# Row shift of the second layer's scores as four rows of the stacked operand, brought by DMA

## The edit

In the second layer `move_shifts` now runs as in the third; the scores have depth 100 and the selector matmuls are gone. ScalarE's copy to `shift_t` waits for the earlier batch's moves.

```diff
-        shift_moved = signal("shift_moved", 0, 0, 64)
+        shift_moved = signal("shift_moved", 0, 64, 64)
...
-                if L == 2 and m is not None:
-                    move_shifts(2, slot, m)
+                if L > 0 and m is not None:
+                    move_shifts(L, slot, m)
                 if n is not None:
                     for part, ready in ((0, kh_ready), (1, kl_ready)):
                         store_parts(L, n, part, khl, ready, k_d[L], KN[L])
...
                 act.wait_ge(shift_t_made.sem, shift_t_made.at(L, m))
-                if L == 2:
+                if L > 0:
                     act.wait_ge(shift_moved.sem, shift_moved.at(L, m - 1))
...
-                depth = SHIFTED if L == 2 else STACK
+                depth = SHIFTED if L > 0 else STACK
...
-            def masked(u):
+            def masked(u, last=False):
                 return mm(score[0:S2, u % 2, :].rearrange("p (a q) -> p a q", a=2), identb[0:S2, 0:S2],
-                          mask_k[0:S2, :].unsqueeze(1).to_broadcast([S2, 2, S]), start=False, stop=False)
+                          mask_k[0:S2, :].unsqueeze(1).to_broadcast([S2, 2, S]), start=False, stop=last)
...
-                if L < 2:
-                    pe.wait_ge(shift_t_ready.sem, shift_t_ready.at(L, m))
+                if L == 0:
+                    pe.wait_ge(shift_t_ready.sem, shift_t_ready.at(0, m))
                 else:
-                    pe.wait_ge(shift_moved.sem, shift_moved.at(2, m))
+                    pe.wait_ge(shift_moved.sem, shift_moved.at(L, m))
...
                         ins = stacked(L, slot, u)
                         if L == 1:
-                            masked(u)
-                            ins = shifted(u)
+                            ins = masked(u, last=True)
                         ins.then_inc(scores_made.sem, 1)
```

## The computation

```python
logits = jnp.einsum('bhqd,bhkd->bhqk', q, k) / jnp.sqrt(jnp.asarray(dh, q.dtype))
neg = (1.0 - mask.astype(q.dtype)) * -1000000000.0
logits = logits + neg[:, None, :, :]
attn = jax.nn.softmax(logits, axis=-1)
attn = attn * group_prob[:, None, :, :]
out = jnp.einsum('bhqk,bhkd->bhqd', attn, v)
```

## The kernel as it stood

| | |
|---|---|
| time, median of 3 runs | 3159.67 us (3156.82 to 3160.73) |
| span of the profiled execution | 3154.9 us |
| PE / PEld / DVE / ACT / POOL busy | 89% / 69% / 64% / 40% / 33% |
| chain that ended last | PE 71%, DVE 13%, issue 8%, DMA 3% |
| 1400 to 1800 us (second layer): PE busy, granted clock, DMA share | 378.16 us of 400, 1.00, 0.77 |
| one step of the second layer | 23.1 us (row maxima start at 1495.75 and 1518.88) |
| first matmul of `probabilities` in that step | 1505.92 us |

### One profiled run, no edit

The page is one execution under the profiler, slowest core; times in us unless marked ns, Lnnn a source line. Parts: engine busy times, 40 slices in busy tenths (PEclk is TensorE's granted clock), DMA queues, the critical chain, the costliest instruction groups (busy, mean ns, idle before and its releaser), DMA issues.

```text
span 3154.9 us, 64464 instructions
## 1 busy us (share of the span) xinstructions
PE 2821.8 (89%) x20232; PEld 2180.5 (69%) x20232; DVE 2009.6 (64%) x4414; ACT 1268.7 (40%) x2724; POOL 1037.1 (33%) x1173
## 2 busy tenths in 40 slices
PE   2899998999999957999999995899999999999998
PEld 2677777777777746776777764676676766767665
DVE  4656666566566526777777775566666665666665
ACT  1333333333333313333343432355554555554554
POOL 2234334334343244444444441122222222222221
PEclk8999999999999979999999998899999999999999
DMA  5554544544545217777777773455444555444552
GB/s 142 109 102 99 108 92 107 104 98 102 97 98 110 56 48 149 163 160 163 160 159 166 159 156 93 85 103 99 98 91 90 99 98 102 87 94 95 100 100 52
DMA packets 351646, 346.31 MB, mean 110 GB/s; under 512 B 119944, under 2 KB 328992, under 8 KB 351456
## 3 DMA queue, kind: packets, MB, share of 16 engines
q1 hardware_dynamic: 318576, 251.58, 43.3%
q0 software_dynamic: 30192, 92.05, 10.4%
q10 hardware_dynamic: 2816, 1.89, 0.2%
HBM read 219.55 MB, written 124.78 MB: 109 GB/s over the span
## 4 chain that ended last, share of the span: by engine, by line
PE 71%; DVE 13%; issue 8%; DMA 3%; ACT 2%; SPq 2%; POOL 1%; DVEq 0%; ACTq 0%; POOLq 0%
PE score L1099 24%; PE dense L1099 19%; PE work L1099 15%; PE o_ps L1099 9%; DVE top L857 6%; DVE qhl L832 2%; DMA k_stack<-k_d 2%; PE work L1111 1%; PE dense L1333 1%; SPq L417 1%; DVE score L879 1%; PE work L1225 1%; DVE xn L824 1%; ACT probs L660 1%; ACT att_n L720 1%
## 5 line engine op out<-in xcount | busy, mean ns | idle before, releaser
L660 ACT ACTIVATE probs<-score 120x512 f32<-120x512 f32 (+1 forms) x1024 | 601.6, 599 | 807.9 <-PE score L1099 799.6
L857 DVE TENSOR_REDUCE top<-score 128x4 f32<-128x480 f32 (+1 forms) x1024 | 660.6, 669 | 396.3 <-PE score L1099 387.8
L1099 PE MATMUL score<-k_stack,q_stack 96*128 96x240 f32 (+1 forms) x1536 | 485.4, 390 | 31.7 <-DVE top L857 20.8
L1099 PE MATMUL dense<-parts_w,turned_parts 128*128 128x512 f32 (+1 forms) x1920 | 496.0, 378 | 0.5 <-DVE att L901 0.5
L1099 PE MATMUL score<-q_stack,k_stack 96*120 96x256 f32 (+1 forms) x2048 | 443.6, 304 | 2.1 <-DMA q_stack<-shift_t 1.0
L1099 PEld LDWEIGHTS score<-q_stack,k_stack 96*120 96x120 f32 (+1 forms) x2048 | 319.3, 186 | 141.7 <-issue 78.6
L879 DVE TENSOR_SCALAR score<-score 120x512 f32<-120x512 f32 x256 | 175.5, 697 | 328.3 <-PE score L1099 328.2
L1099 PEld LDWEIGHTS score<-k_stack,q_stack 96*128 96x128 f32 x1536 | 297.8, 195 | 108.1 <-DVE top L857 63.8
L1099 PEld LDWEIGHTS dense<-parts_w,turned_parts 128*128 128x128 f32 x1920 | 327.0, 190 | 57.9 <-issue 13.0
L1099 PE MATMUL dense<-turned_parts,parts_w 128*128 128x256 f32 x2304 | 314.3, 287 | 7.5 <-POOL turned_parts L511 7.5
L1099 PEld LDWEIGHTS dense<-turned_parts,parts_w 128*128 128x128 f32 x2304 | 294.1, 192 | 9.8 <-issue 4.2
(11 more groups left out here) (161 smaller groups left out, 4521.4 us busy)
## 6 DMA issues: line engine op xcount, KB each, us to landing
q_stack<-q_d SPq DMA_DIRECT2D x576, 128.0 KB, 4.7
q_d<-qhl SPq DMA_DIRECT2D x192, 256.0 KB, 2.2
k_stack<-k_d SPq DMA_DIRECT2D x192, 128.0 KB, 7.2
k_stack<-k_d SPq DMA_DIRECT2D x384, 60.0 KB, 5.8
x_d<-y SPq DMA_DIRECT2D x64, 256.0 KB, 2.2
x_in<-x_d POOLq DMA_DIRECT2D x64, 256.0 KB, 5.7
x_res<-x_d POOLq DMA_DIRECT2D x64, 256.0 KB, 4.5
k_d<-khl SPq DMA_DIRECT2D x64, 256.0 KB, 2.3
```

Source lines behind the costliest of these rows:

```text
L660: act.activation(probs[0:KQ[L], u % NPR, :], score[0:KQ[L], u % 2, :], ACT.Exp, scale=SCALE)\
L857: dve.tensor_reduce(top[:, t, heads * j:heads * (j + 1)], score[:, u % 2, 0:heads * keys].rearrange("p (h k) -> p h k", h=heads), AX.X, AL ...
L1099: return pe.matmul(dst, lhs, rhs, start=start, stop=stop, skip_group_check=True)
```

## Expected

It took the second layer's stack loads, delayed behind the moves in SyncE's queue, as the larger loop: about 3.1 us times 32 steps, about 100 us, giving 3258 us, range 3215 to 3290 us.

## On the chip

Change in run time: +4.2%.

| | before | after |
|---|---|---|
| time | 3160.2 us (3156.8 to 3166.9) | 3292.1 us (3289.7 to 3294.7) |
| ratio to before | | 1.0423, 95% interval 1.0409 to 1.0437 |
| profiled execution's span | 3154.9 us | 3288.8 us |
| 1400 to 1800 us, all in the second layer: PE busy, granted clock | 378.2 us, 1.00 | 325.7 us, 0.89 |

The kernel is slower by 131.9 us, which is 4.1 us for each of the 32 steps of the second layer. The forecast was 3258 us with a range up to 3290 us: the direction came out, the size fell outside. Times of before in the rounds of the experiments vary from 3152.4 to 3157.7 us, so experiments are compared by their ratios.

A forecast was written before the change was run, and what follows sets the result against it.

The forecast's parts named there:

- The wait for the moves: Second layer, before the first scores: TensorE waits 4.2 us a step for four small DMAs, arriving at about 1510.1.
- The saving: Second layer's score section: two selector matmuls per unit removed, 0.26 us a unit, 2.1 us a step, 66 us over 32 steps.
- TensorE's loop: Second layer, TensorE's own order: 4.2 us of waiting less 2.1 us of matmuls, +2.1 us a step.
- Which loop sets the end: Second layer: the larger loop, stack loads behind the moves in SyncE's queue, sets the step, about 3.1 us times 32.
- The load path as a cost: SyncE's queue, second layer: moves ahead of the k stores shift stack loads 3.6 us later; a step grows 3 to 3.6 us.
- The floor for the TensorE loop, +67 us: Second layer: if stack loads land faster than now, TensorE's loop alone still adds 67 us, giving 3227 us.
- The best case of the other side, 3094 us: Second layer: moves land almost at once, loads have slack, latency wholly hidden, giving 3094 us; chance of faster 0.06.
- the wrong loop: SyncE's queue in the second layer, with stack loads behind the moves: about 3.1 us a step.
- the right one: TensorE's order in the second layer, waiting for the moves: +2.1 us a step.

## Looking back

### Why the prediction was wrong

The main cause of the slowdown is that TensorE must wait for four small DMAs (the moves) between the turned shifts and its first score matmul, with nothing to do meanwhile. The gap grew from 0.41 to 4.43 us in the step that was looked at, and by 4.2 us in the mean of all steps. The matmul saving that should have paid for a part of it came to nothing. With the moves placed behind the stores of the k parts, so that they delay the stack loads less (the twelve DMAs that bring the next batch's operands), the kernel took 3290 us (1.042 times before) with that wait and 3174 us (1.007 times) without it.

The two halves of a step, as means over the 24 to 29 steps that lie between 1230 and 1940 us of each trace:

| kernel | row maxima to first score, us | first score to next row maxima, us | step, us |
|---|---|---|---|
| before | 10.16 | 12.98 | 23.14 |
| changed | 14.35 | 12.96 | 27.30 |
| changed, 16 extra matmuls in the wait | 14.10 | 12.07 | 26.16 |
| changed, moves behind the k stores | 14.57 | 12.69 | 27.27 |
| changed, both of these | 14.39 | 11.66 | 26.05 |
| before, without shift and selector matmuls | 10.06 | 12.53 | 22.60 |

Point by point:

- **The wait for the moves: right in size.** The forecast had 4.2 us more of waiting a step, and the first half of a step, from the row maxima to the first score, grew by 4.2 us. Two small slips cancel in it: the landing time counts from the start of the last issue, and the forecast added it to the end; the last move then took 2.1 us and not 1.9, and TensorE started 0.2 us after it. The Trainium skill, DMA: Bandwidth & Descriptors, section "Anatomy of one DMA — SWDGE (gpsimd) path", gives a DMA issued by GpSimd a fixed cost of about 2.0 us, beside a part that grows with its size; the 2.1 us from the issue of the last 8 KB move to its landing, here from SyncE's queue, is close to it.
- **The saving: 2.1 us a step forecast, nothing measured. This step failed, and it made TensorE's loop too cheap.** The second half of a step, in which the scores lie, took 12.98 us before and 12.96 us after. Two things ate the saving. First, the low clock: a gap of some 3.7 us without matmuls goes with 2.9 and 4.3 us of matmuls at half clock in the two steps looked at, in the very section that was shortened. Filling the gap with 16 useless matmuls kept the clock at 1.00 and made the kernel 1.3% faster (1.3 us a step); with the stack loads moved forward as well the second half takes 11.66 us, so the low clock costs 1.3 us a step. Second, even at full clock the section shrank by 1.3 us and not by 2.1: one pair of units in four saved 0.04 us for the 0.5 us forecast, because its score buffer comes free only with ScalarE's exponential, and 0.13 us more went to VectorE's table product. The forecast took a row at full clock, multiplied by the number of units, and asked neither what a standstill does to the matmuls behind it nor what else holds the score section.
- **Which loop sets the end: wrong.** The forecast gave that to the stack loads behind the moves in SyncE's queue, with 3.1 us a step, and its 3258 us rest on that term. With the loads issued 2.5 us earlier the kernel took the same 3290 us. In the changed kernel the loads land some 1 us before they are needed. They land faster than before (5.1 us for 5.8), and the row maxima start later, since TensorE is late itself.
- **The load path as a cost: real, but second.** When the scores did not wait, and the moves stood ahead of the k stores, the late loads alone gave 3357 us, worse than the change. TensorE then stood 6 us a step just ahead of the row maxima, which ran at about half clock and so lengthened the load loop itself, from 10.1 to 12.0 us between row maxima and first score. The two delays overlap; they do not add.
- **The floor for the TensorE loop, +67 us, was too low** by the lost saving: 4.2 us of wait, less 1.3 us of saving, plus 1.3 us of clock is 4.2 us a step, times 32 about 133 us; 131.9 us were measured.
- **The best case of the other side, 3094 us, was too good.** With no shift and no moves the kernel took 0.994 times before, about 18 us less. Of the 2.1 us a step, 0.8 went as told above, and the stack loads then hold the row maxima up by 0.75 us.

So the direction was right, and the wait of TensorE, which makes it so, was in the forecast at its right size. That the time came as near as 34 us is in part luck: the forecast took the wrong loop with 3.1 us a step, and the right one, which it priced at 2.1, measured 4.1.

What stays open: the 2.7 us that one queue takes to issue four moves are over half of the wait, and no run spread them over two queues or made them one DMA.

### What to carry to other kernels

Think twice before a value that is needed at once goes through DMA: four transfers of 8 KB took 4.2 us from the first issue to the last landing, here against 1.3 us of matmul time saved at most. In the third layer the same moves show no wait of TensorE from 2400 to 2800 us, since other matmuls stand between. When a change makes TensorE stand in each pass (3.7 us here), ask what the matmuls behind the wait take at half clock (1.3 us more a step here). A saving on one engine counts only as far as the other engines let it through: here an exponential on ScalarE kept a quarter of it back. And when two loops are close in length, taking one wait away proves little by itself: shorten the other loop first, then remove the wait.

### What the runs showed of the hardware

Adding 16 matmuls of 512 columns a step to a standing TensorE made the kernel faster (3292.1 to 3248.1 us; by the ratios to before 1.3%, 41 us), with the granted clock from 1400 to 1800 us going from 0.89 to 1.00. In the run whose stack loads came late by up to 2.5 us, that clock was 0.98. Issuing one move of 8 KB, from eight rows of `shift_t` into one partition, took 0.63 to 0.69 us of SyncE's queue, against 0.32 to 0.39 us for a stack load of 60 or 128 KB. The time to land of the same k loads differed from run to run: a median of 5.0 to 5.4 us in the kernels that wait for the moves, 5.8 us before, 6.5 us where the moves stood first and nothing waited. No run shows why.
